# Second attention: side work placed on other steps and banks, its constants loaded beside the experts

### What is the reference?

```python
def _L1_attn_ref(content, Wq, Wk, Wv):          # 16 heads of 8
    scores = jnp.einsum('bqhd,bkhd->bhqk', Q, K) / math.sqrt(HEAD_DIM)
    alpha = jax.nn.softmax(scores, axis=-1)
    alpha = jnp.where(causal, alpha, 0)          # masked after the softmax
    return jnp.einsum('bhqk,bkhd->bqhd', alpha, V)

def _L1_ffn_ref(x, w_gate, w_up, w_down):       # every operand rounded to fp4 in blocks of 16
    h = jax.nn.silu(fp4_linear(x, w_gate)) * fp4_linear(x, w_up)
    return fp4_linear(h, w_down)

h = _layernorm(x) * (1 + ca) + sa
x = x + ga * _L1_attn_ref(h, ...)
h = _layernorm(x) * (1 + cb) + sb
return x + gb * _L1_ffn_ref(h, ...)
```

### What was edited?

1. The weights, the mask, the ones and the six constant row blocks of Q9 and K9 are loaded by the experts' SyncE program, into buffers that live through both stages.
2. The turned maxima (`max_rows`) no longer have a bank of their own use (bank 7): they pass through the two banks of the turned scores, counted together by `t_full` and `t_read`. The scores have two banks where they had three, and run 15 steps ahead where they ran 13; ScalarE copies the maxima one step behind TensorE, and spreads them one and three steps after that.
3. The product of four heads (`mix`) is issued in four parts over four steps, row sums first; the ring of exponents has 12 places where it had 8. GpSimd masks two units with one instruction.
4. The feed-forward part has banks 7 and 5 (0 and 1 for the last batch), its turned middle goes through bank 6, one half after the other, and its stages lie on later and wider spaced steps, closer together for the last three batches. The two roundings have separate buffers.

Cut to its core:

```diff
-        experts(nc, t, mem, banks, ew)
-        attention_causal(nc, t, mem, banks, out)
+        causal_in = causal_buffers(nc, ctx)
+        experts(nc, t, mem, banks, ew, causal_in)
+        attention_causal(nc, t, mem, banks, causal_in, out)
...
             for e in range(2):
                 tokens(e, e)
+            for k, w in causal_in["W"].items():
+                sp.dma_start(w[:], t[f"L1_{k}"]).then_inc(causal_in["w_in"], 16)
+            for k in ("causal", "ones_in"):
+                sp.dma_start(causal_in[k][:], t[k]).then_inc(causal_in["w_in"], 16)
+            for n in range(3):
+                for rows, pick in ((causal_in["K9"][9 * DH:, n], t["pick_max"]), (causal_in["Q9"][9 * DH:M_ROW, n], t["pick_max"][0:M_ROW - 9 * DH])):
+                    sp.dma_start(rows.rearrange("p h s -> p (h s)"), pick).then_inc(causal_in["tails_in"], 16)
...
-        S_bank, T_bank, O_bank, B_bank = (banks[0], banks[1], banks[5]), banks[2:4], banks[4], banks[7]
+        S_bank, T_bank, O_bank, A_bank = banks[0:2], banks[2:4], banks[4], banks[6]
         NS = len(S_bank)
-        A_bank, F_bank = banks[6], (banks[7], banks[6])
+        F_of = lambda q: banks[0:2] if q == B - 1 else (banks[7], banks[5])
...
-        S_LEAD, T_LEAD, EXP_LEAD, MIX_LAG = 13, 2, 1, 5
+        S_LEAD, T_LEAD, EXP_LEAD, MIX_LAG = 15, 2, 1, 4
...
-        STEPS = range(-40, NH * B + 44)
+        STEPS = range(-56, NH * B + 40)
+        M_STEP = -5
...
+        def units_through(i):
+            return i + 1 + min((i + 2) // MG + 1, 2 * B)
...
+        def rows_through(m):
+            return max(MG * m + M_STEP + T_LEAD + 1, 0) + m + 1
...
-        TAKE, STATS, XN, PROJ = -31, -29, -27, -26
-        GATHER = -39
-        M_AT = 5
-        OUT, FSTATS, FNORM, QIN, FFN_IN, GATED, QMID, FFN_MID, FIN = 17, 20, 21, (23, 27), 28, 32, (32, 36), 37, 39
+        GATHER = (-53, -51, -49, -47)
+        SHARE, TAKE, SCALE, STATS, NORM, XN, PROJ = -42, -40, -38, -35, -33, -31, -30
+        STEADY = dict(out=20, back=21, att=22, scale=24, stats=27, norm=29, hn=31, modulate=32, qin=(35, 41), ffn_in=42, gate=43,
+                      silu=45, up=46, gated=48, qmid=(48, 57), mid=58, down=61, fin=62)
+        DRAIN5 = dict(STEADY, qin=(35, 38), ffn_in=39, gate=40, silu=41, up=42, gated=43, qmid=(43, 48), mid=49, down=51, fin=52)
+        DRAIN6 = dict(STEADY, scale=23, stats=25, norm=26, hn=27, modulate=28, qin=(30, 33), ffn_in=34, gate=35, silu=36, up=37,
+                      gated=38, qmid=(38, 43), mid=44, down=46, fin=47)
+        POST = [STEADY] * (B - 3) + [DRAIN5, DRAIN6, DRAIN6]
...
+            def next_t_bank(n):
+
+                if n > 2:
+                    pe.wait_ge(t_read, n - 2)
+                return T_bank[(n - 1) % 2]
+
             def max_rows(m):
 
                 pe.wait_ge(mparts_ready, m + 1)
-                if m >= 3 and m % 2:
-                    pe.wait_ge(read_out, (m - 3) // 2 + 1)
-                elif m >= 6:
-                    pe.wait_ge(fy_ready, m // 2 - 2)
-                elif m:
-                    pe.wait_ge(m_copied, m)
+                bank = next_t_bank(rows_through(m))
...
-                if (g - MIX_LAG) % 4 == 0 and 0 <= (g - MIX_LAG) // 4 < NU // 4:
-                    mix((g - MIX_LAG) // 4)
-                if (g + M_AT) % MG == 0 and 0 <= (g + M_AT) // MG < 2 * B:
-                    max_rows((g + M_AT) // MG)
+                k, part = divmod(g - MIX_LAG, 4)
+                if 0 <= k < NU // 4:
+                    mix(k, part)
+                if (g - M_STEP) % MG == 0 and 0 <= (g - M_STEP) // MG < 2 * B:
+                    max_rows((g - M_STEP) // MG)
...
-                pool.tensor_tensor(pM[:, i % 8, :, :], pT[:, i % 8, 0:4:3, :], causal[:], ALU.mult).then_inc(masked, 1)
+                at = i % RING
+                pool.tensor_tensor(pM[:, at:at + 2, :, :], pT[:, at:at + 2, 0:4:3, :],
+                                   causal[:].unsqueeze(1).broadcast_to([P, 2, 2, P]), ALU.mult).then_inc(masked, 1)
```

More of the change, by code:

```diff
@@ L164, in program, with causal_buffers, sb @@
             route(nc, t, mem, rt, banks, ew)
-        experts(nc, t, mem, banks, ew)
-        attention_causal(nc, t, mem, banks, out)
+        causal_in = causal_buffers(nc, ctx)
+        experts(nc, t, mem, banks, ew, causal_in)
+        attention_causal(nc, t, mem, banks, causal_in, out)
+def causal_buffers(nc, ctx):
+    def sb(name, shape, dt=F32):
+        return ctx.enter_context(nc.sbuf_tensor(name, shape, dt))
+    return {
+        "W": {k: sb(f"L1_{k}", [P, P]) for k in ("Wq", "Wk", "Wv")},
+        "causal": sb("causal", [P, 2, P]),
+        "ones_in": sb("ones_in", [P, 4, 32]),
+        "Q9": sb("Q9", [M_ROW + 3 * MG, 3, NH, S], BF16),
+        "K9": sb("K9", [M_ROW + 3 * MG, 3, NH, S], BF16),
+        "w_in": ctx.enter_context(nc.semaphore("L1_w_in")),
+        "tails_in": ctx.enter_context(nc.semaphore("L1_tails_in")),
+    }
 def rel_tables(nc, ctx):
@@ L1069, in _, with experts @@
                     do()
-def experts(nc, t, mem, banks, ew):
+def experts(nc, t, mem, banks, ew, causal_in):
     with ExitStack() as ctx:
@@ L1207, in _, with attention_causal @@
                     dve.tensor_copy(ye[:, p, 4, :], banks[7][:, 0:P]).then_inc(y_ready, 1)
-def attention_causal(nc, t, mem, banks, out):
+def attention_causal(nc, t, mem, banks, causal_in, out):
     with ExitStack() as ctx:
@@ L1223, in attention_causal @@
         WgT, WuT, WdT = (mem[k] for k in ("WgT", "WuT", "WdT"))
[L1224 to L1226 removed]
+        Wq, Wk, Wv = (causal_in["W"][k] for k in ("Wq", "Wk", "Wv"))
+        causal, ones_in, Q9, K9, w_in, tails_in = (causal_in[k] for k in ("causal", "ones_in", "Q9", "K9", "w_in", "tails_in"))
+        half_neg = sb("L1_half_neg", [P, TB])
         ident_b, minus_b = sb("ident_bf16", [P, P], BF16), sb("minus_ident_bf16", [P, P], BF16)
[L1228 removed]
+        RING = 12
         Y = sb("Y", [P, 2, TB, 2, P])
@@ L1250, in attention_causal @@
         fstats, fmv = sb("ffn_stats", [P, TB, 6]), sb("ffn_mv", [P, TB, 2])
-        fvar, frstd, fshift = sb("ffn_var", [P, TB]), sb("ffn_rstd", [P, TB]), sb("ffn_shift", [P, TB])
+        fvar, frstd, fshift = sb("ffn_var", [P, 2, TB]), sb("ffn_rstd", [P, TB]), sb("ffn_shift", [P, TB])
         hqT = sb("hqT", [P, TB, P])
         gate, mid = sb("ffn_gate", [P, TB, FI]), sb("ffn_mid", [P, TB, FI])
-        size, step = sb("ffn_size", [P, TB * FI]), sb("ffn_step_size", [P, TB * FI])
-        amax, qinv = sb("ffn_amax", [P, TB * FI // QBLK]), sb("ffn_qinv", [P, TB * FI // QBLK])
+        work = {name: (sb(f"{name}_amax", [P, n // QBLK]), sb(f"{name}_qinv", [P, n // QBLK]), sb(f"{name}_size", [P, n]),
+                       sb(f"{name}_step_size", [P, n])) for name, n in (("hn", TB * P), ("mid", TB * FI))}
         mT = sb("mT", [P, 2, 3, P])
@@ L1278, in attention_causal @@
         scores_done, max_done = sem("L1_scores_done"), sem("L1_max_done")
[L1279 to L1282, removed]
+        mparts_ready, m_ready = sem("L1_mparts_ready"), sem("L1_m_ready")
+        t_full, t_read, masked, mix_done = (
+            sem(n) for n in ("L1_t_bank_full", "L1_t_bank_read", "L1_masked", "L1_mix_done"))
         oT_copied, att_full, read_out, added = (
@@ L1307, in on, with after @@
             return due(g, at) is not None
-        X_of = lambda q: X[:, TB * q:TB * q + TB, :]
-        G_of = lambda kind, q: G[:, kind, q:q + 1, :].broadcast_to([P, TB, P])
-        TAKE, STATS, XN, PROJ = -31, -29, -27, -26
-        GATHER = -39
-        M_AT = 5
-        OUT, FSTATS, FNORM, QIN, FFN_IN, GATED, QMID, FFN_MID, FIN = 17, 20, 21, (23, 27), 28, 32, (32, 36), 37, 39
+        def after(g, stage, late=0):
+            return [q for q in range(B) if g == NH * q + POST[q][stage] + late]
         @block.sync
@@ L1340, in store @@
                 sp.dma_start(out_v[q], res[:, q % 2, :, :]).then_inc(stored[q % 2], 16)
[L1342 to L1347, removed]
+            for q in range(B + 5):
                 if q < B:
                     place_parts(q)
-                if q >= 3:
-                    store(q - 3)
+                if q >= 5:
+                    store(q - 5)
             for p in range(2):
@@ L1418, in mix @@
-            def mix(k):
+                mm.then_inc(t_full, 1)
+            def mix(k, part):
                 q, m = k // 4, k % 4
-                if m == 0:
-                    pe.wait_ge(v_ready, 2 * q + 2)
[L1423 to L1429, removed]
+                full = lambda g: pT[:, (4 * k + g) % RING, :, :]
+                cut = lambda g: pM[:, (4 * k + g) % RING, :, :]
+                if part < 2:
+                    if part == 0:
+                        pe.wait_ge(t_read, units_through(4 * k + 3))
+                        if m == 0 and q:
+                            pe.wait_ge(oT_copied, q)
+                    for g in range(4):
+                        mm = pe.matmul(O_bank[32 * g:32 * g + 32, S:2 * S], ones_in[:, m, :],
```

(166 more changed lines are left out.)

148 lines of the change are left out of this document (70 added, 78 removed).

### What did one profiled run look like?

How to read it: one execution, slowest core, us unless ns; L and a number is a source line. 1 busy time by engine, 2 the same in 40 slices (tenths; PEclk the granted TensorE clock), 3 DMA queues, 4 the chain that set the end, 5 groups by cost and what they waited for, 6 DMA issues and landing times. The chain is left out here.

```text
span 1060.3 us, 29528 instructions
## 1 busy us (share of the span) xinstructions
PE 783.3 (74%) x11835; PEld 578.8 (55%) x11835; DVE 549.4 (52%) x1307; ACT 436.6 (41%) x1129; POOL 309.8 (29%) x448
## 2 busy tenths in 40 slices
PE   2289989798988989895189996157668667677643
PEld 1168778577776878684167775024435435444432
DVE  1448565546464565676422333035565665666653
ACT  0155636454544545442033331136545445454410
POOL 0410102020201111107500001236765666545720
PEclk7589989899897989896589998558888787797875
DMA  8241101101010101001222331433112022020000
GB/s 256 59 168 13 17 9 16 12 14 12 13 13 10 18 7 16 10 9 55 92 79 64 101 109 54 73 103 80 42 47 75 15 62 71 5 65 7 6 6 5
DMA packets 111734, 49.95 MB, mean 47 GB/s; under 512 B 77335, under 2 KB 104730, under 8 KB 110874
## 3 DMA queue, kind: packets, MB, share of 16 engines
q1 hardware_dynamic: 101954, 36.00, 14.2%
q10 hardware_dynamic: 7600, 7.88, 2.2%
q0 software_dynamic: 2048, 4.20, 1.5%
HBM read 34.40 MB, written 13.66 MB: 45 GB/s over the span
## 5 line engine op out<-in xcount | busy, mean ns | idle before, releaser
L688 ACT ACTIVATE probs<-bank,negmax 128x256 f32<-128x256 f32 x256 | 118.6, 471 | 62.3 <-DVE negmax L764 53.6
L1759 DVE TENSOR_REDUCE L_negmax<-bank 128x2 f32<-128x512 f32 x128 | 87.9, 691 | 104.3 <-PE bank L1389 102.9
L764 DVE TENSOR_REDUCE negmax<-bank 128x2 f32<-128x512 f32 x128 | 87.5, 684 | 84.7 <-PE bank L497 84.3
L530 PE MATMUL bank<-VT,pT 128*32 128x64 f32 (+1 forms) x7168 | 122.5, 216 | 1.9 <-DVE om L772 1.6
L695 ACT ACTIVATE pT<-bank 128x512 f32<-128x512 f32 x128 | 76.5, 598 | 106.0 <-PE bank L507 105.9
L530 PEld LDWEIGHTS bank<-VT,pT 128*32 128x32 f32 x7168 | 104.8, 112 | 25.1 <-issue 23.7
L1561 POOL TENSOR_TENSOR L_pT_masked<-L_pT,causal 128x256 f32<-128x256 f32 x128 | 98.0, 777 | 26.4 <-ACT L_pT L1674 26.0
L491 PE MATMUL bank<-keys,Qc 64*128 64x256 f32 x512 | 79.2, 431 | 23.8 <-DMA Qr<-queries_dram 15.8
L497 PE MATMUL bank<-EK,Qr 128*128 128x128 f32 (+1 forms) x512 | 93.6, 330 | 0.0
L497 PEld LDWEIGHTS bank<-EK,Qr 128*128 128x128 f32 x512 | 77.4, 205 | 23.4 <-issue 23.4
L507 PE MATMUL bank<-ident,probs 128*128 128x128 f32 x512 | 84.0, 289 | 1.6 <-ACT pT L695 1.3
(11 more groups left out here) (235 smaller groups left out, 1329.2 us busy)
## 6 DMA issues: line engine op xcount, KB each, us to landing
Q<-qk_parts_dram SPq DMA_DIRECT2D x16, 288.0 KB
K<-qk_parts_dram SPq DMA_DIRECT2D x48, 96.0 KB
Qr<-queries_dram SPq DMA_DIRECT2D x256, 4.0 KB
G<-mod_rows_dram SPq DMA_DIRECT2D x2, 2048.0 KB, 9.2
W_sb<-in_W12T SPq DMA_DIRECT2D x8, 512.0 KB, 4.4
qk_parts_dram<-qk_parts SPq DMA_DIRECT2D x8, 384.0 KB, 2.7
expert_in<-zeros ACTq DMA_DIRECT2D x8, 320.0 KB, 3.4
xe<-expert_in SPq DMA_DIRECT2D x8, 320.0 KB, 3.0
```

The costliest lines, as they stand in the source:

```text
L530: mm = pe.matmul(O_bank[u % 2][rows, jj * P + at:jj * P + at + (QT * DH if at else 64)], pT[:, u % 2, jj, c, rows], vals, start=(n == 0 an ...
L688: a = act.activation(probs[:, u % 4, jj, :], S_bank[u % 4][:, jj * S:(jj + 1) * S], ACT.Exp, bias=negmax[:, u % 4, jj:jj + 1], accum_out=s ...
L764: dve.tensor_reduce(negmax[:, u % 4, :], S_bank[u % 4][:].rearrange("p (j n) -> p j n", j=2), AX.X, ALU.max, negate=True).then_inc(max_don ...
L1759: dve.tensor_reduce(negmax[:, i // MG % 2, :, i % MG], S_bank[i % NS][:].rearrange("p (c n) -> p c n", c=TB), AX.X, ALU.max, negate=True). ...
```

### How long did it take before?

| | before |
|---|---|
| median of 3 runs | 1070.32 us (1059.16 to 1071.33) |
| profiled execution | 1062.08 us, span 1060.3 us |
| mean granted TensorE clock | 0.834 |
| PE busy over the span | 783.3 us (74%) |
| DVE / ACT / POOL busy over the span | 549.4 / 436.6 / 309.8 us |

### What was predicted before the run?

It took in-order waiting as the bound: TensorE stands still 86.5 of 297 us in the second attention's steady stretch. 1070 less 9, less 33, plus 2 gave about 1030 us (1022 from the profiled execution); forecast 1028, range 988 to 1060.

### What happened to the run time?

Run time went down by 2.9%.

The changed kernel takes 1035.54 us (median of 4 runs, 1032.97 to 1037.76); the kernel before 1068.31 us (median of 4 runs, 1059.16 to 1071.33). The ratio is 0.9706, 95% interval 0.9641 to 0.9772: 2.3 to 3.6% faster.

What follows compares the result with a forecast made beforehand.

Steps and rivals of the forecast that it cites:

- The head: Start of the second attention: with constants loaded during the experts, batch 0's gather lands in about 3 us, giving back about 9 us.
- The maxima: Steady stretch: score maxima come two steps earlier for `max_rows`, so about 20 of TensorE's 30.0 us of waits go.
- The spaced rounding and the middle moved off the projections: Steady stretch: moving the feed-forward middle and spacing the rounding takes most of 8.3 and 7.5 us, say 11.
- The exponents: Steady stretch: the four-part product and side copies put elsewhere save about 10 of TensorE's 29.4 us when the exponent is late.
- The price of two score banks, the shared maxima and the longer masks: Steady stretch: two score banks, maxima in the exponents' banks and double-length mask instructions may cost about 8 us.
- The stretch's net: Steady stretch of the second attention: gains from maxima, middle and rounding, and exponents, less the banks-and-masks cost, net 33 us.
- The tail: After the steady stretch: one batch's latency chain, stages moved, not removed, more of batches 5 and 6 left: 0 to 3 us worse.

### Why was the prediction right or wrong?

The main cause of the measured outcome is that TensorE no longer stands still for the row maxima, and the longer lead of the scores (the number of steps that they run ahead) is by itself enough for that. In the kernel before, TensorE stood 30.0 us of the 297 us steady stretch in front of the turning of the row maxima (`max_rows`), because the last of eight scores whose maxima it needs were issued only in the step just ahead. The one change of the lead from 13 to 15 steps, made alone in the kernel before, took that wait to 0.8 us and the time from 1065.6 us (the kernel before, run beside it) to 1038.0 us: 27.7 us, where the whole change gained 32.8. It is not the only way: with the lead put back to 13 the changed kernel takes 1042.0 us, still 23.6 us below the kernel before, and the wait is 10.9 us. Which of its other parts does that is open.

Loading the constants beside the experts gives about 10 us more: with it and the lead alone the kernel takes 1025.3 us, less than the whole change's 1035.5. Beside these two the other parts of the change cost 7 to 10 us.

- **The time.** Forecast 1028 us, 988 to 1060 (its terms add up to 1030); measured 1035.5. The direction and the range held; the time came 7.5 us above the forecast, and the tail's miss alone is more than that. That it came so close is in part luck, as the terms below erred both ways.
- **The head: about 9 us, by a gather that no longer shares the DMA engines with the constants.** Measured 9.0 us; with the loads put back at the stage's start in the changed kernel the head is 10.0 us longer and the gather lands as late as before. The Trainium skill, "DMA: Bandwidth & Descriptors", section "Issuing engines are not separate DMA queues", says that transfers issued by different engines run on the same 16 DMA engines and interleave. The traces agree: GpSimd's gather took 11.8 us from its last issue to its use beside SyncE's constants, and 1.7 us without them.
- **The maxima: 20 of the 30.0 us of TensorE's waits.** 26.1 us went. The mechanism is the forecast one, and its weight was underrated: alone it gains nearly as much as the whole change. In the changed kernel, though, putting the lead back to 13 costs only 6.5 us, because the other parts relieve the same wait in another way (it is 10.9 us then, not 30.0). Nor is it idle time that this costs: TensorE idles 57.5 us of that stretch against 59.1 with 15 steps, but is busy 214.9 us against 207.6, at a granted clock of 0.83 against 0.85. The gains of the parts don't add, and the forecast added them.
- **The spaced rounding and the middle moved off the projections: 11 us gained.** TensorE's two waits there, for the middle's copies (8.3 us) and for its rounding (7.5 us), did go, though the lead alone had already taken them to 5.8 and 2.5. But the spacing as such was a loss, and this step failed: with the side work of five batches close together again the changed kernel takes 1026.3 us, 9.2 us less. Spread over ten steps, one batch's second rounding lies on top of the next batch's first on VectorE, and TensorE waited 16.0 us for the rounded rows, against 1.0 before and 6.0 with the work close.
- **The exponents: 10 of 29.4 us.** 9.9 went (19.5 left). With the lead alone 23.4 are left, so about 6 of that needs no split product; with the lead of 13 in the changed kernel 18.0 are left, so the lead isn't needed either.
- **The price of two score banks, the shared maxima and the longer masks: 8 us.** TensorE's new wait for the score banks is 12.1 us (12.9 with the lead back at 13, none with the lead of 15 and three banks, so it isn't the lead's). What these parts cost in time no run separates. Two further new waits of TensorE, 15.0 us more for rounded rows and 3.1 for the gate, belong to the side work and not to this price: they are what the spacing's 11 us of gain left out. The stretch's net, 30.2 us against a forecast of 33, came out close by luck, because the terms erred both ways.
- **The tail: 0 to 3 us worse.** This step failed: it is 13.7 us longer (49.2 to 62.9). The forecast called it a chain of one batch's latency whose stages are moved, not removed. The finish of the last three batches moved from 39 steps behind a batch's first unit to 52, 47 and 47, so more of it fell past the last unit: VectorE has 33.4 us of work in the tail where it had 22.8, TensorE 29.5 where it had 20.4, and TensorE's wait there for the rounded middle grew from 14.3 to 22.1 us. Part of the steady stretch's gain is such work put off. A better order of the same work made the tail 3.8 us shorter; that the other 10 us come from the amount of work fits these numbers, but no run took that work away by itself. With the lead and the early constants alone in the kernel before the tail stays at 47.9 us.
- **The clock.** It had no term in the sum. With the lead alone in the kernel before, the 2025 matmuls of the steady stretch took 198.8 us where 2026 had taken 210.5, at a granted clock of 0.86 instead of 0.83 (means over the stretch, in which it changed between 2.4 and 1.2 GHz); that is 12 of the 28.8 us by which the stretch fell, and how much of the 12 the clock alone makes no run separates. The Trainium skill, "TensorE: Matmul & The Clock Gate", section "What's actually happening", says that the throttled state is the default and that activity releases it; in this pair the trace agrees, TensorE's idle time having fallen from 86.5 to 69.3 us. Over all the kernels the amount of idle time alone doesn't order the clock: the changed kernel with the lead back at 13 idles 57.5 us of its stretch at a granted clock of 0.83, and the kernel before with the lead and the early constants 69.6 us at 0.87.

### What carries over to other kernels?

In a static schedule, look first at how many steps lie between a producer's last instruction and the consumer that waits for all of them: one constant can be enough for most of the gain, and a run with it alone shows that. A second run, the whole change without it, shows whether the other parts reach the same gain another way. Before work is spread over more steps, lay its steps modulo the period beside those of the next iteration, on the engine that does both. Count in the tail what a later step postpones.

### What was not expected of the hardware?

- Taking a wait away shortened the work too: with the lead alone, TensorE's idle time down by 17 us, its busy time for the same matmuls fell by 12 us, at a granted clock 0.03 higher. The amount of idle time alone doesn't foretell this: in the changed kernel a lead of 13 or 15 leaves the idle time within 2 us, and the busy time differs by 7.3 us, at granted clocks of 0.83 and 0.85.
- Two masks in one GpSimd instruction of 128x512 took 1.31 us on the mean, against 2 x 0.78 us for two of 128x256: 98.0 us of masks became 83.6. TensorE's list of waits hardly shows it, as the masks had 0.9 us there before and have none after; no run changed the masks alone.
